# A graph layer on one core: projections moved from the node stage into the edge stage, masks prepared three blocks ahead, four row slots

### Which function is being tuned?

```python
edge_index = jnp.stack([src, dst])
xn = _layernorm(x, axis=-1)
x = x + gnn(xn, edge_index, ...) + mix(xn, ...)
x = x + ffn(_layernorm(x), ...)

def gnn(x, edge_index, W, att_src, att_dst, bias):     # 4 heads of 64
    # 6250 self loops are added to the edges
    h = jnp.einsum('nd,hdf->nhf', x, W)
    a_src, a_dst = (h * att_src).sum(-1), (h * att_dst).sum(-1)
    e = leaky_relu(a_src[src] + a_dst[dst], 0.2)
    alpha = segment_softmax(e, dst)
    return segment_sum(h[src] * alpha[:, :, None], dst).reshape(N, 256) + bias

def mix(x, w_qkv, mem_kv, w_out, b_out, g_out, g_pre): # linear attention, 4 heads of 32
    q, k, v = split(rmsnorm(x, g_pre) @ w_qkv)         # 4 memory columns join k and v
    q = softmax(q, over the features) * SCALE
    k = softmax(k, over the nodes)
    out = (k^T v, per head) applied to q
    return rmsnorm(out @ w_out + b_out, g_out) + x

def ffn(x, ...):                                       # 8 experts, the best 2 for each row
    ...
```

### Which lines change?

`node_stage` and `edge_stage` become one `main_stage`, with one set of waits and no barrier between the parts. The node part makes only the table rows; x is loaded in seven groups, and norms are made per group. In the edge part there are four row slots; the logits of a block's targets are first selected to one matrix (`dsel`) by VectorE, so that one product replaces two; this and the mask are made three blocks ahead and transposed two ahead. The sums of a block are added one block later (four products and eight additions, as before). The first 152 blocks are straight code on TensorE, VectorE and ScalarE, the other 251 a loop of four; GpSimd loops by four throughout. The straight code carries, between blocks, the unit rows a second time, their transposes, the query, key and value products and the base rows (`projections`, one tile a block from block 4 on), the key softmax and context (`keys`), and the queries (`mixing`, one tile a block, seven in eight blocks); queries, keys and values pass through DRAM (`qkv_rows`).

```diff
-        acc = sb("acc", [P, ACC_W * 4])
-        region = sb("region", [P, TILES * (KV_W + HID)])
+        acc = sb("acc", [P, ACC_C * HC + TILES * DIM])
+        region = sb("region", [P, REGION])
...
-            node_stage(nc, ctx, locals())
             edge_buffers = {}
-            edge_stage(nc, locals())
+            main_stage(nc, locals())
...
-    SL = 3
+    SL = 4
+    A0 = 4
+    K0 = A0 + TILES + 4
+    B0 = K0 + 4
+    C0 = B0 + 18
+    C_STEP = 8
+    BASE_AT = 8 + XG
+    FREE_FROM = C0 + C_STEP * (X_GROUPS - 1) + BASE_AT + XG + 2
+    FREE_FROM += (-FREE_FROM) % SL
...
         # GpSimd
             def body(n, s):
-                pool.wait_ge(block_ps, n + 1)
+                if not isinstance(n, int) or n >= SL:
+                    pool.wait_ge(block_ps, n - (SL - 1))
                 pool.wait_ge(idx_ready, n + 1)
...
-            repeat(pool, Own(pool, None), 0, BLOCKS, SL, 0, body)
+            for n in range(SL):
+                body(n, n)
+            repeat(pool, Own(pool, None), SL, BLOCKS, SL, 0, body)
...
         # ScalarE
-                for k in range(2):
-                    m = act.activation(maskT[:, s, k, :], ps_s[s][:, 0:P], ACT.Copy, scale=here[:, k, at(n)])
-                m.then_inc(maskT_ready, 1)
+                act.activation(maskT[:, s % 2, :], ps_s[s % 2][:, 0:P], ACT.Copy).then_inc(maskT_ready, 1)
...
         # TensorE
-            def prepare(n, s):
-                c = pe.value_load(column[0:1, at(n)], min_val=0, max_val=ACC_C - 2)
+            def turn(n, s):
                 pe.wait_ge(mask_ready, n + 1)
-                pe.transpose(ps_s[s][:, 0:P], mask[:, s].rearrange("p j w -> p (j w)"), ident[:, :]).then_inc(maskT_ps, 1)
+                pe.transpose(ps_s[s % 2][:, 0:P], mask[:, s % SL].rearrange("p j w -> p (j w)"), ident[:, :]).then_inc(maskT_ps, 1)
+
+            def node_logits(n, s):
                 pe.wait_ge(maskT_ready, n + 1)
-                for k in range(2):
-                    m = pe.matmul(ps_s[s][:, 2 * P:2 * P + SUB * 8], maskT[:, s, k, :], dblk[:, bass.ds(c + k, 1), :].squeeze(1),
-                                  start=k == 0, stop=k == 1)
-                m.then_inc(dlog_ps, 1)
+                pe.matmul(ps_s[s % 2][:, 2 * P:2 * P + SUB * 8], maskT[:, s % 2, :],
+                          dsel[:, s % SL].rearrange("p j c -> p (j c)"), start=True, stop=True).then_inc(dlog_ps, 1)
...
-            def body(n, s, last=False):
-                if not last:
-                    prepare(n + 1, (s + 1) % SL)
+            def body(n, s, ahead=2):
+                if ahead == 2 or n + 1 < BLOCKS:
+                    node_logits(n + 1, s + 1)
+                if ahead == 2 or n + 2 < BLOCKS:
+                    pe.wait_ge(logits_ready, n + 1)
+                    turn(n + 2, s + 2)
                 pe.wait_ge(w_ready, n + 1)
...
+            def projections(n):
+                a = n - A0 - 1
+                if 0 <= a < TILES:
+                    pe.wait_ge(a_xr, a + 1)
...
+                    across(a, a_xr, a_xT_ps)
+                a = n - A0 - 3
+                if 0 <= a < TILES:
...
+                    for c in range(KC):
+                        m = pe.matmul(ps_x[2 + a % 2][:, 0:3 * HID], xrT[:, a % 2, c * P:(c + 1) * P], w_q[:, c, :],
+                                      start=c == 0, stop=c == KC - 1)
+                    m.then_inc(a_qkv_ps, 1)
...
+            for n in range(FREE_FROM):
+                body(n, n % SL)
+                projections(n)
+                keys(n)
+                mixing(n)
...
+            repeat(pe, Own(pe, None), FREE_FROM, BLOCKS - 3, SL, 0, body)
...
         # VectorE
             def prepare(n, s):
-                dve.tensor_tensor(mask[:, s], bcast(rel[:, bass.ds(n * SUB, SUB)], 2, WIN), bcast(win, 1, SUB),
-                                  ALU.is_equal).then_inc(mask_ready, 1)
+                c = dve.value_load(column[0:1, at(n)], min_val=0, max_val=ACC_C - 2)
+                own.do(dve.tensor_scalar(t8[:, 0, :], drep[:, bass.ds(c, 1), :].squeeze(1), here[:, 0, at(n)], None, ALU.mult))
+                own.do(dve.scalar_tensor_tensor(out=t8[:, 1, :], in0=drep[:, bass.ds(c + 1, 1), :].squeeze(1),
+                                                scalar=here[:, 1, at(n)], in1=t8[:, 0, :], op0=ALU.mult, op1=ALU.add))
+                own.step(dve.tensor_tensor(dsel[:, s % SL], bm, bcast(t8[:, 1, :], 1, SUB), ALU.mult))
+                own.do(dve.tensor_tensor(mask[:, s % SL], bcast(rel[:, bass.ds(n * SUB, SUB)], 2, WIN), bcast(win, 1, SUB),
+                                         ALU.is_equal))
+                dve.sem_inc(mask_ready, 1)
...
-            def body(n, s, last=False):
+            def body(n, s, ahead=3):
                 logits(n, s)
-                if not last:
-                    prepare(n + 1, (s + 1) % SL)
+                if ahead == 3 or n + 3 < BLOCKS:
+                    prepare(n + 3, s + 3)
                 weigh(n, s)
-                if not isinstance(n, int) or n >= 2:
-                    accumulate(n - 2, (s + 1) % SL)
+                if not isinstance(n, int) or n >= 1:
+                    accumulate(n - 1, (s + 3) % SL)
...
+            def projections(n):
...
+                if 0 <= a < TILES:
+                    dve.wait_ge(a_xr, a + 1)
+                    own.do(dve.scalar_tensor_tensor(out=x_all[:, a, :], in0=xr[:, a % XR, :], scalar=un_scale[:, a:a + 1],
+                                                    in1=x_all[:, a, :], op0=ALU.mult, op1=ALU.add))
+                    dve.tensor_tensor(x_all[:, a, :], x_all[:, a, :], bias_row[:, :], ALU.add).then_inc(a_base, 1)
+                a = n - A0 - 4
+                if 0 <= a < TILES:
...
+                    own.do(dve.tensor_copy(qkv[:, a % 2, 0:3 * HID], ps_x[2 + a % 2][:, 0:3 * HID]))
+                    dve.sem_inc(a_qkv, 1)
...
+                        own.do(dve.tensor_tensor(kmb[r, :], kmb[r, :], k, ALU.max))
```

More of the change, by code:

```diff
@@ new lines, in carve @@
+        return v
+    rows = carve(SL, SUB, ROW)
+    mask = carve(SL, SUB, WIN)
+    maskT = carve(2, P)
+    dsel = carve(SL, SUB, 8)
+    wts = carve(2, SUB * G_HEADS, WIN).rearrange("p s (j h) w -> p s j h w", h=G_HEADS)
+    over_rows = used[0]
+    rel = carve((BLOCKS + 1) * SUB)
+    lg = carve(2, SUB, G_HEADS)
+    ex = carve(2, SUB, G_HEADS)
+    z = carve(SUB, G_HEADS)
+    lr = carve(SUB, G_HEADS)
+    t8 = carve(2, 8)
+    idx = carve(SL * SUB, dt=I32)
+    here = carve(2, BLOCKS)
+    bases = carve(BLOCKS, dt=I32)
@@ new lines, in main_stage, with in_tail @@
+    column = carve(BLOCKS + 1, dt=I32)
+    offset = carve(BLOCKS, dt=I32)
+    bases_f = carve(2, BLOCKS)
+    win_i = carve(WIN, dt=I32)
+    win = carve(WIN)
+    part_i = carve(1, dt=I32)
+    part = carve(1)
+    badn = carve(2)
+    xr = carve(XR, DIM)
+    xrT = carve(2, DIM)
+    w_q = carve(KC, 3 * HID)
+    qkv = carve(2, KV_W + HID)
+    tail = [TAIL]
+    def in_tail(size):
+        v = acc[:, tail[0]:tail[0] + size]
+        tail[0] += size
+        assert tail[0] <= LATE
+        return v
@@ new lines, in main_stage, with under @@
+    small = in_tail(8 * TILES * G_HEADS).rearrange("p (a b) -> p a b", a=8)
+    spread = in_tail(SUB * P)
+    drow = in_tail(TILES * 8)
+    sd3 = in_tail(TILES * 8).rearrange("p (t c) -> p t c", c=8)
+    dst_f = in_tail(BLOCKS * SUB)
+    g["edge_buffers"].update(locals())
+    over = [0]
+    def under(*shape):
+        size = shape[0] * shape[1]
+        v = region[:, over[0]:over[0] + size]
+        over[0] += size
+        assert over[0] <= over_rows
+        return v.rearrange("p (a b) -> p a b", b=shape[1])
@@ L203, in node_stage, with sem @@
+    late[0] = kv_at
+    mixed = after_x(2 * XG, DIM).rearrange("p (s j) c -> p s j c", s=2)
+    late[0] = max(late[0], kv_at + 2 * XG * (2 * HID + 4))
+    q_in = after_x(2 * XG, HID).rearrange("p (s j) c -> p s j c", s=2)
+    base_in = after_x(2 * XG, DIM).rearrange("p (s j) c -> p s j c", s=2)
+    late[0] = LATE
+    dif, bad, badc = (after_x(1, BLOCKS * SUB)[:, 0, :] for _ in range(3))
     with ExitStack() as ctx:
+        def sem(name):
+            return ctx.enter_context(nc.semaphore(name))
@@ L234, in node_stage @@
[L234 to L245, removed]
@@ new lines, in main_stage @@
+        (a_xr, a_xT_ps, a_xT, a_qkv_ps, a_qkv, a_base) = (sem("a_" + n) for n in ("xr", "xT_ps", "xT", "qkv_ps", "qkv", "base"))
+        qkv_out = [sem(f"qkv_out{i}") for i in range(2)]
+        base_out = sem("base_out")
+        kmax_ready, kmax_T, kdiag, kmax_ps = sem("kmax_ready"), sem("kmax_T"), sem("kdiag"), sem("kmax_ps")
+        kv_loaded = [sem(f"kv_loaded{i}") for i in range(2)]
+        k_shift, k_exp, k_used = sem("k_shift"), sem("k_exp"), sem("k_used")
+        ctx_ps, c_ready, cT_ps, cT_ready, m_ps, m_ready = (sem(n) for n in ("ctx_ps", "c_ready", "cT_ps", "cT_ready", "m_ps", "m_ready"))
@@ L266, in node_stage, with step, group_at, tile_at @@
         N_LOADS = 12
```

(210 more changed lines are left out.)

1020 lines of the change are left out of this document (430 added, 590 removed).

### What did one profiled run look like?

The page is one execution under the profiler, slowest core; times in us unless marked ns, Lnnn a source line. Parts: engine busy times, 40 slices in busy tenths (PEclk is TensorE's granted clock), DMA queues, the critical chain, the costliest instruction groups (busy, mean ns, idle before and its releaser), DMA issues. The chain is left out here.

```text
span 3511.7 us, 48402 instructions
## 1 busy us (share of the span) xinstructions
PE 2248.3 (64%) x8337; PEld 1721.2 (49%) x8338; DVE 2108.6 (60%) x6886; ACT 787.2 (22%) x2362; POOL 1879.9 (54%) x1845
## 2 busy tenths in 40 slices
PE   5946666666666666666666666656666234299996
PEld 3634544445444444444444444444444223288885
DVE  6757676677666666666666666656666366233332
ACT  2421111111111122222222222222222044122221
POOL 0036566656565666666666666666666226434443
PEclk9967677777777777777766667777677655599998
DMA  5213333333333334434433433333333698478887
GB/s 157 100 38 93 89 93 92 92 89 94 89 92 88 95 100 109 110 104 110 111 107 107 109 109 97 83 89 89 86 88 88 101 207 226 129 199 215 215 215 187
DMA packets 272263, 411.85 MB, mean 117 GB/s; under 512 B 71216, under 2 KB 202676, under 8 KB 271976
## 3 DMA queue, kind: packets, MB, share of 16 engines
q0 software_dynamic: 98592, 245.59, 28.5%
q1 hardware_dynamic: 164928, 163.40, 16.4%
q10 hardware_dynamic: 8712, 2.53, 0.4%
HBM read 340.72 MB, written 77.04 MB: 119 GB/s over the span
## 5 line engine op out<-in xcount | busy, mean ns | idle before, releaser
L730 POOL DMA_INDIRECT region<-node_table,region x1612 | 1584.5, 983 | 951.7 <-issue 492.3
L818 PE MATMUL ps_p<-region 128*128 128x260 f32 x3224 | 1205.5, 539 | 0.5 <-DVE region L882 0.5
L892 DVE SCALAR_TENSOR_TENSOR acc<-ps_p,region,acc 32x65 f32 x3224 | 909.8, 282 | 349.2 <-issue 194.9
L818 PEld LDWEIGHTS ps_p<-region 128*128 128x128 f32 x3224 | 837.3, 272 | 164.9 <-DVE region L882 0.9
L808 PE MATMUL ps_s<-acc,region 128*128 x1612 | 338.0, 341 | 629.3 <-ACT region L755 502.4
L808 PEld LDWEIGHTS ps_s<-acc,region 128*128 128x128 f32 x1612 | 290.3, 254 | 768.7 <-issue 768.7
L755 ACT ACTIVATE region<-ps_s,region 128x128 f32<-128x128 f32 x806 | 252.5, 364 | 781.8 <-PE ps_s L805 333.4
L762 ACT ACTIVATE region<-region 128x16 f32<-128x16 f32 x403 | 86.9, 216 | 1229.9 <-DVE region L878 835.8
L805 PE MATMUL ps_s<-ident,region 128*128 128x128 f32 x403 | 143.2, 355 | 296.5 <-DVE region L869 203.7
L1571 POOL DMA_INDIRECT sum_rows<-region,rows_of x112 | 174.7, 1560 | 270.9 <-DVE region L1670 246.3
L876 DVE TENSOR_TENSOR region<-region,ps_s 128x16 f32<-128x16 f32 x403 | 69.0, 171 | 411.8 <-remote 200.0
(11 more groups left out here) (260 smaller groups left out, 1747.2 us busy)
## 6 DMA issues: line engine op xcount, KB each, us to landing
region<-in_W_dram SPq DMA_DIRECT2D x112, 512.0 KB
region<-node_table,region POOLq DMA_INDIRECT x1612
xe<-expert_in SPq DMA_DIRECT2D x56, 258.0 KB, 3.8
node_table<-acc SPq DMA_DIRECT2D x49, 132.0 KB, 1.8
agg_rows<-acc SPq DMA_DIRECT2D x28, 227.5 KB
acc<-node_table SPq DMA_DIRECT2D x7, 910.0 KB
acc<-agg_rows SPq DMA_DIRECT2D x7, 910.0 KB
acc<-in_x_dram SPq DMA_DIRECT2D x7, 896.0 KB, 16.4
```

What stands on the lines that cost most here:

```text
L730: pool.indirect_dma_start(out=rows[:, s, j, :], out_offset=None, in_=table[:, :], in_offset=bass.IndirectOffsetOnAxis(ap=idx[:, s * SUB + ...
L818: m = pe.matmul(ps_p[s][:, 0:G_HEADS * HC], wts[:, s, j].rearrange("p h w -> p (h w)"), rows[:, s, j, 0:G_HEADS * HC], start=j == 0, stop= ...
L892: m = dve.scalar_tensor_tensor(out=a, in0=ps_p[s][r, h * HC:(h + 1) * HC], scalar=here[r, k, at(n)], in1=a, op0=ALU.mult, op1=ALU.add)
```

### What were the times without the change?

| | before |
|---|---|
| time, median of 3 | 3510.63 us |
| the profiled execution's own time | 3513.61 us |
| its span | 3511.7 us |
| mean granted TensorE clock (1 is full speed) | 0.747 |
| PE busy | 2248.3 us (64%) |
| VectorE (DVE) busy | 2108.6 us (60%) |
| GpSimd (POOL) busy | 1879.9 us (54%) |
| ScalarE (ACT) busy | 787.2 us (22%) |
| first gather of the edge stage | 220.75 us |

### What was expected?

The prediction took GpSimd to set the edge stage's pace before and VectorE after. From 3511 us it took 87 for the earlier start, added 30 for slower blocks and 10 for hand-overs: 3464 us, range 3350 to 3570.

### What happened to the run time?

Change in run time: +4.4%.

The changed kernel takes 3666.21 us (median of 8 runs, 3658.90 to 3671.25) where the kernel before takes 3510.41 us (8 runs beside it): a ratio of 1.0441, 95% interval 1.0428 to 1.0454. It is slower by 156 us.

A forecast was written before the change was run, and what follows sets the result against it.

The forecast's parts named there:

- The edge stage starts 87 us earlier: Node stage: products, base rows and key maximum move out; first gather near 130 us, first logits near 150 instead of 236.
- GpSimd sets the pace before, and VectorE after: Edge stage: GpSimd 5.9 us a block before, 5.7 with four slots; VectorE, given more work, 6.1 in looped blocks.
- The selection adds some 1.0 us to a block: VectorE, edge stage: two small selections and one masking at about 0.2 us each, plus one more register load.
- A crowded block takes 7.1 us: First 152 blocks, straight code: 105 with projections or mixing at 7.1 us, 47 at 5.9, together 1025 us.
- A looped block takes 6.1 us: 251 looped blocks on VectorE: 4.38 us, some 1.0 added, 2.8 of loop gap per four blocks; 1535 us in all.
- The strongest way to the other side: In 105 straight blocks with projections or mixing, TensorE and VectorE wait in turn: 8.3 us each, near 3590 us; slower 0.29.

### Why was the prediction wrong?

The main cause of the loss is the selection of the target logits, which the change put on VectorE for every block. With it left out (one column serving all blocks) the changed kernel took 3450.46 us, 0.9858 of the kernel before, instead of 1.0441: a difference of 5.8% of the time for a register load and three small operations a block, more than the whole loss of 4.4%.

The prediction was 3464 us, 47 us faster; the change cost 156 us. The step that failed is the price of VectorE's path through one block: the selection was put at 1.0 us and took 1.4 to 1.6, and blocks with more work were put at 7.1 us and took 7.6 to 8.2. Point by point (an undisturbed block is one that VectorE goes through without a stop):

- **The edge stage starts 87 us earlier.** Right: the first gather fell from 220.75 to 123.05 us (130 was forecast), the first weights from 236.7 to 142.6, 94 us.
- **GpSimd sets the pace before, and VectorE after.** The second half is right: after the change VectorE works or issues in a looped block without a wait for another engine, and with the selection left out the kernel became faster. The first half rests on a misread row. A gap of 2.72 us ahead of one gather was taken for the cost of a turn of GpSimd's loop of three blocks. The first gathers of four blocks in a row, just ahead of that one, in the kernel before:

```profile
2345.21 0.95 POOL L730 DMA_INDIRECT region<-node_table,region  x1 [2.70 <-remote]
...
2351.38 0.95 POOL L730 DMA_INDIRECT region<-node_table,region  x1 [1.11 <-issue]
...
2357.02 0.95 POOL L730 DMA_INDIRECT region<-node_table,region  x1 [0.53 <-issue]
...
2362.36 0.95 POOL L730 DMA_INDIRECT region<-node_table,region  x1 [0.30 <-issue]
```

  The first and the last of them stand at the same place of the turn, with 2.70 and 0.30 us. Over the whole stage the gaps ahead of the three blocks of a turn average 1.2 to 1.5 us each, and at each place some are only 0.30. So these gaps are not the price of a turn. GpSimd's own work is 5.1 us a block, not 5.9; what made up the rest of the 6.2 us before is not shown, and so neither is it that GpSimd set the pace. The sum for the looped blocks did not suffer, since it went by VectorE.
- **The selection adds some 1.0 us to a block.** This is the main term that failed. It was summed from three operations at 0.2 us each and about 0.4 us for one register load. Measured, it is 1.43 us in straight code (5.77 against 4.34 us for a block with and without it) and about 1.6 us in a loop (6.2 against 4.6). The operations took 0.23, 0.23 and 0.19 us, as priced; what was too small is the idle time between them. In the loop VectorE stood idle for 0.71 us ahead of the first, which needs the register load, and for 0.26 us before the second, 0.97 us where 0.4 was in the sum. With fixed columns and no register load, the 152 straight blocks took 0.71 us less in the mean (6.70 instead of 7.41), so the register load and the addresses made from it are what holds VectorE up. A wait of 0.2 us ahead of the weights is new as well and was not in the sum; it stays when the selection is left out, so it is the new pipeline's.
- **A crowded block takes 7.1 us.** It took 8.2 with a projection and 7.6 with mixing; the 152 straight blocks took 1126 us instead of the 1025 forecast. Of the 1.1 us by which a projection block was missed, the selection is 0.4; the projection's own work, put at 1.9, cost 2.3 (8.1 against 5.8 us for a straight block without other work), which is another 0.4; and 0.2 is a slip, since the sum's own terms, 5.4 and 1.9, make 7.3 and not 7.1.
- **A looped block takes 6.1 us.** It took 6.58: 6.2 when undisturbed, where 5.4 was in the sum, and 1.5 us of stops per four blocks, where 2.8 was in it. The 2.8 came from one wait of 3.35 us that ended with an event, and so had no more to do with the loop than GpSimd's gap; that it was too large hid part of the miss, which is luck. 250 blocks took 1644 us instead of 1535. The two misses, 101 and 109 us, less 7 at the start, make up the 202 us between forecast and measurement to within a few us.
- **The strongest way to the other side** was named as TensorE and VectorE waiting for each other in crowded blocks, 8.3 us each. The size was met, the mechanism was not: with VectorE's projection work taken away, and TensorE's kept, the projection blocks fell from 8.20 to 6.28 us, and the time from 1.0441 to 1.0226 of the kernel before. It was VectorE's work, and not the two engines' waiting for each other.

A rule of the Trainium skill stands beside the selection's price: "VectorE: DVE Perf Modes", in the section on the TRN2 errata, says that SBUF latency lies open between instructions and that small tiles pay it each. The trace agrees that an operation has a large fixed part: one on 128x8 took 0.23 us, one on 128x512, with 64 times the elements, 0.69 us. That part was in the sum, though, at 0.2 us an operation; what the sum lacked are the stretches of 0.71 and 0.26 us around the register load.

What the new pipeline itself brought can be read from the runs without the selection, in which VectorE has room. In loops a block still took 6.38 us, against 6.22 before the change: masks three blocks ahead, one product fewer and a fourth slot gave nothing there. Undisturbed looped blocks took 4.6 us, but about one in four lost some 4 to 8 us with nothing shown that VectorE waited for; with fixed columns, too, stops kept the average up (5.35 us undisturbed, 6.76 on average). Part of that idle time costs nothing, since the gathers alone need 5.1 us a block. Unrolling the late blocks on three engines brought 1.0142 of the kernel before instead of 1.0441 with the selection, and 0.9542 instead of 0.9858 without it. With the selection most of that is the undisturbed block, 5.77 us instead of 6.2, in which VectorE no longer computes its addresses from a loop count; without it the average fell from 6.38 to 5.92. So the loop, on top of the selection, cost about 3%; with both gone (the logits are then those of other nodes) the kernel is 4.6% faster than before.

What the stops are is not settled. The trace shows where they lie: the register and semaphore instructions that VectorE's queue handles by itself, which the views leave out, took about 0.7 us each in them, where nine in ten take 0.32 us or less. From 1500 to 2300 us there are 210 of 0.6 to 0.76 us in the looped run without the selection, 55 in the changed kernel, 72 in the kernel before, and 101 and 54 in straight code without and with the selection. So in the stops of the looped run it is mostly VectorE's own queue that is slow, and not another engine that is late; why is open. "Runtime: NRT & Kernel Launch" of the Trainium skill says in its section on instruction fetch that instructions come in blocks of 256 and that a branch to a block that is no longer held waits for a transfer. Stops that come about once a turn and shrink in straight code would fit; but the queues that the trace records as carrying instructions moved 4 packets from 1500 to 2300 us in the changed kernel, none in the looped run without the selection, where the stops were largest, and 53 in straight code with the selection, so a transfer per turn is not seen, and some stops remain in straight code. No run separated this from other causes. Nor was the kernel before tried with the masks ahead or the fourth slot alone.

### What carries over to other kernels?

Before a change gives work to an engine, sum that engine's whole path through one unit of work, gaps included, and compare it with the pace; VectorE was 60% busy, but its path was 4.4 us in a pace of 6.2, and a selection of 1.6 us fills that. Price a small operation that takes its address from a register by the distance between its neighbours in a trace, not by its duration: here 0.65 us of operations cost 1.4 to 1.6 us. And where a loop's average lies above its undisturbed turns, unroll it once as a test before shortening its body: with the loop kept, cutting a block from 6.2 to 4.6 us moved its average by 0.2. Take a gap for the price of a loop turn only when it comes back at the same place of every turn; one row does not show that.

### What did the hardware show?

- Shorter loop bodies were not faster in step: undisturbed blocks of 6.2, 5.35 and 4.6 us averaged 6.58, 6.76 and 6.38 us in loops of four, while in straight code 5.77 and 4.34 us averaged 6.02 and 5.92. Four gathers, at 5.1 us, are a floor under all of these averages.
- In VectorE's stops in the loops its queue's own register and semaphore instructions took about 0.7 us each, where nine in ten take 0.32 us or less; the cause is open.
- The granted TensorE clock was lower although TensorE had fewer products to do (2750 instead of 3253 in the late blocks): 0.63 there, a mean between its levels of 1.2 and 2.4 GHz, where 0.72 stood before, with TensorE waiting for VectorE between its products (2.27 us ahead of those that begin at 2007.30 us); without the selection, in straight code, it was 0.74. The products took longer (585 against 539 ns in the mean) without setting the pace: those begun at 2007.30 us were done by 2010.64, and VectorE came to add them at 2013.86. The windows view (window, its length, then busy time of PE, PEld, DVE, ACT, POOL, granted clock, DMA share, GB/s) of the changed kernel's straight and looped blocks, of the same late blocks in the kernel before, and of the late blocks in straight code without the selection:

```profile
142.00:1268.00 1126.00, 721.42 (x2316) 534.23 (x2316) 850.59 (x2866) 179.00 (x686) 589.45 (x608) 0.75 0.39 108
1268.00:2913.00 1645.00, 996.32 (x2750) 752.44 (x2749) 1101.51 (x3998) 152.92 (x746) 982.48 (x992) 0.63 0.31 82
...
1205.00:2759.00 1554.00, 975.99 (x3253) 722.99 (x3251) 988.92 (x3367) 349.72 (x1084) 986.12 (x998) 0.72 0.37 99
...
1300.00:2500.00 1200.00, 723.45 (x2236) 537.07 (x2237) 753.76 (x2648) 116.50 (x610) 798.42 (x812) 0.74 0.34 92
```
